# Two images per unit with the width split over partitions, diffusion state in PSUM, and corner sums made by TensorE

**Trace summary.** The page is one execution under the profiler, slowest core; times in us unless marked ns, Lnnn a source line. Parts: engine busy times, 40 slices in busy tenths (PEclk is TensorE's granted clock), DMA queues, the critical chain, the costliest instruction groups (busy, mean ns, idle before and its releaser), DMA issues.

```text
span 1075.6 us, 7428 instructions
## 1 busy us (share of the span) xinstructions
PE 615.5 (57%) x2314; PEld 399.7 (37%) x2314; DVE 673.3 (63%) x685; ACT 214.2 (20%) x577; POOL 629.0 (58%) x588
## 2 busy tenths in 40 slices
PE   1987999459894678958843567423222322322233
PEld 1773443123684344425323433323222322322233
DVE  6799999843888676959796446543344334334433
ACT  2721000031623223143222411200000000000000
POOL 0000000004888777877787777777777777777773
PEclk9997999769996878987985597655555555555555
DMA  6331000054222233233222583333333333333331
GB/s 217 127 114 53 0 0 1 0 104 114 85 75 73 79 93 93 78 89 92 84 84 88 134 253 103 93 107 103 107 97 106 107 98 107 102 107 98 106 107 56
DMA packets 58144, 100.35 MB, mean 93 GB/s; under 512 B 10168, under 2 KB 39040, under 8 KB 57856
## 3 DMA queue, kind: packets, MB, share of 16 engines
q0 software_dynamic: 27648, 75.53, 23.7%
q1 hardware_dynamic: 30464, 24.42, 8.4%
HBM read 79.13 MB, written 20.78 MB: 93 GB/s over the span
## 4 chain that ended last, share of the span: by engine, by line
POOL 58%; issue 20%; DVE 12%; PE 6%; DMA 2%; ACT 2%; SPq 1%; POOLq 0%; DVEq 0%
POOL pixels L378 57%; PE acc L1037 3%; DVE rsum L434 2%; SPq L351 1%; DVE shared L586 1%; DVE shared L576 1%; DMA table<-scratch 1%; DVE h_pad L597 1%; DVE shared L556 1%; PE acc L1005 1%; DVE shared L580 1%; PE acc L959 1%; DMA x<-x_in 0%; DVE scratch L415 0%; DVE scratch L430 0%
## 5 line engine op out<-in xcount | busy, mean ns | idle before, releaser
L378 POOL DMA_INDIRECT pixels<-table,index_now x576 | 626.8, 1088 | 180.2 <-issue 171.8
L748 DVE TENSOR_TENSOR pixels<-pixels,side 128x2304 f32<-128x2304 f32 (+1 forms) x64 | 148.2, 2315 | 258.1 <-DMA pixels<-table,index_now 257.9
L1056 PE MATMUL side<-const,sums 128*128 128x128 f32 x320 | 74.1, 387 | 353.5 <-DVE sums L761 327.5
L1037 PE MATMUL acc<-shared,const 128*128 128x512 f32 x400 | 197.9, 640 | 24.9 <-DVE shared L576 24.9
L1056 PEld LDWEIGHTS side<-const,sums 128*128 128x128 f32 x320 | 53.2, 199 | 370.3 <-issue 237.1
L370 POOL COPY index_now<-index 128x72 uint32 x8 | 2.0, 250 | 251.1 <-DMA table<-scratch 251.1
L921 ACT ACTIVATE sampled_T<-side 128x384 f32<-128x384 f32 (+1 forms) x128 | 49.7, 433 | 405.4 <-PE side L1056 405.4
L1037 PEld LDWEIGHTS acc<-shared,const 128*128 128x128 f32 x400 | 78.8, 205 | 130.8 <-issue 110.3
L1064 PEld LDWEIGHTS side<-filt,sampled_T 128*128 128x128 f32 x640 | 126.5, 296 | 0.0
L1064 PE MATMUL side<-filt,sampled_T 128*128 128x64 f32 x640 | 126.0, 374 | 0.0
L755 DVE TENSOR_TENSOR pixels<-pixels 128x1152 f32<-128x1152 f32 x64 | 86.9, 1358 | 8.3 <-ACT pixels L910 6.3
(11 more groups left out here) (158 smaller groups left out, 744.8 us busy)
## 6 DMA issues: line engine op xcount, KB each, us to landing
table<-corner_w SPq DMA_DIRECT2D x8, 1225.0 KB
pixels<-table,index_now POOLq DMA_INDIRECT x576, 2.8
table<-scratch SPq DMA_DIRECT2D x16, 528.0 KB, 10.4
x<-x_in SPq DMA_DIRECT2D x2, 1024.0 KB, 7.2
out_dram<-x SPq DMA_DIRECT2D x16, 128.0 KB
const<-const_in SPq DMA_DIRECT2D x1, 641.0 KB, 6.0
xn_next<-bn_in SPq DMA_DIRECT2D x1, 384.0 KB, 7.3
off_w<-offw_in SPq DMA_DIRECT2D x1, 288.0 KB, 7.0
```

The costliest lines, as they stand in the source:

```text
L378: pool.indirect_dma_start(out=pixels[:, w % COLS, k, :], out_offset=None, in_=table, in_offset=bass.IndirectOffsetOnAxis(ap=index_now[:, o ...
L748: dve.tensor_tensor(quads[:, 0:cells, :], quads[:, 0:cells, :], weights[:, 0:cells].unsqueeze(2).to_broadcast([P, cells, C]), ALU.mult)\
L1037: pe.matmul(bank(t, "pde", i), eye, prod[:, prod_slot(n, j), :], start=j == 0, stop=j == PRODS - 1)\
L1056: ins = pe.transpose(turned[:, r, (i - a) * P:(i - a + 1) * P], sums[:, j % 2, i * P:(i + 1) * P], eye)
```

**Old kernel.**

| | before |
|---|---|
| time, median of 3 runs | 1075.31 us (1075.18 to 1075.54) |
| the profiled execution's own time | 1077.43 us |
| its span in the profile | 1075.6 us |
| TensorE matmul busy | 615.5 us (57%) |
| VectorE busy | 673.3 us (63%) |
| ScalarE busy | 214.2 us (20%) |
| GpSimd busy | 629.0 us (58%) |
| mean granted TensorE clock | 0.726 |
| first and last gather issued, from the span's start | 252.8 and 1059.6 us |
| chain of work that ended last | GpSimd 58%, issue 20%, VectorE 12%, TensorE 6% |

**Reference program.**

```python
x = x + L0(_gn(x))          # _gn: group norm, 32 groups of 2 channels
x = x + L1(_gn(x))

# L0, on s0 = h = h0 = fsrc (normalised x)
g  = relu(_bn(_dwconv(h, wg), ...));  g1 = relu(_bn(_dwconv(h, wg1), ...))   # depthwise 3x3
gy, gx = _sobel(h)                                                            # reflected edges
Dx = 1.0 / (gy * gy / LAM2 + 1.0);  Dy = 1.0 / (gx * gx / LAM2 + 1.0)
ux = 0.5 * (roll(g, 1, axis=2) - roll(g, -1, axis=2))
vy = 0.5 * (roll(g1, 1, axis=3) - roll(g1, -1, axis=3))
Ax, Ay, Bx, By, E = g * DT, g1 * DT, Dx * DT, Dy * DT, (ux + vy) * DT
D = 1.0 / (1.0 + 2.0 * Bx + 2.0 * By)
for _ in range(5):
    prev = h
    h = D * (c0 * h0 - 2.0 * E * h + cm_x * roll(h, 1, axis=2) + cp_x * roll(h, -1, axis=2)
             + cm_y * roll(h, 1, axis=3) + cp_y * roll(h, -1, axis=3))
    h = h + D * (2.0 * DT) * fsrc
    h0 = prev
return relu(_bn(h, ...))

# L1: a 3x3 convolution gives each pixel 9 offsets and 9 masks; each of the 9 taps is sampled
# bilinearly (4 corners of 64 channels) at its moved place
wi = conv(x, w_offset) + b_offset
sampled = (v00 * (1 - dy) * (1 - dx) + v01 * (1 - dy) * dx + v10 * dy * (1 - dx) + v11 * dy * dx) * mask
out = einsum('bkcp,fck->bfp', col, w)
```

**Change tried.** The kernel is laid out anew. There are four units of two images. A unit's 128 partitions hold side (left or right half of the width), image and row, and 16 columns of 64 channels (1024 elements) lie along them. So there are still 64 gathered columns of 128 partitions, 16 for each unit. Unit 0's first layer runs alone; the first layer of each next unit is spread over the 16 columns of the unit before it. Shifts over the middle of the image, over rows and over channels are matrix products with 25 constant 128 x 128 matrices (identity, moved, swapped, negated and so on).

- Diffusion: the state stays in PSUM. VectorE makes five products of a half unit (512) each and TensorE adds them, shifted, into the target, along with the force term; VectorE also seeds the target with `c0` times the state before.
- Columns: VectorE only weighs the corners (and writes them to another tile); the two halvings are gone, and for each pair of taps TensorE adds the four corners by four matrix products with the identity, which also turn them.
- Five gather buffers instead of four; the gathers stand written out instead of in a loop, and read the indices in place.

Sizes and order:

```diff
-IMGS = P // H
-TILES = B // IMGS
-WC = W * C
+IMGS = 2
+UNITS = B // IMGS
+SIDES = 2
+WS = W // SIDES
+WC = WS * C
...
+HEAD = ("sum1 centre1 square1 scale1 turn grad den conv-0 log conv-1 seed conv-2 conv-3 pq own da coef init "
+        "pde-0 pde-1 pde-2 pde-3 pde-4 final sum2 centre2 square2 scale2 "
+        "turn2a off-0 samp-0 turn2b off-1 samp-1").split()
+
+BESIDE = ("sum1 centre1 square1 scale1", "turn grad den conv-0", "log conv-1 seed conv-2", "conv-3 pq own da",
+          "coef init", "pde-0", "pde-1", "pde-2", "pde-3", "pde-4", "final sum2 centre2", "square2 scale2",
+          "turn2a off-0", "samp-0 turn2b off-1", "samp-1", "")
+ORDER = [(0, piece) for piece in HEAD]
+for u in range(UNITS):
+    for w in range(WS):
+        ORDER.append((u, f"column-{w}"))
+        if u + 1 < UNITS:
+            ORDER += [(u + 1, piece) for piece in BESIDE[w].split()]
```

The column on VectorE and on TensorE (`mm` is a plain matmul):

```diff
-                dve.tensor_tensor(quads[:, 0:cells, :], quads[:, 0:cells, :],
-                                  weights[:, 0:cells].unsqueeze(2).to_broadcast([P, cells, C]), ALU.mult)\
...
-                dve.tensor_tensor(px[:, :, 0:2 * C], px[:, :, 0:2 * C], px[:, :, 2 * C:4 * C], ALU.add)\
...
-                dve.tensor_tensor(sums[:, j % 2, 0:K2 * C].rearrange("p (k c) -> p k c", c=C),
-                                  px[:, :, 0:C], px[:, :, C:2 * C], ALU.add).then_inc(s_sums, 1)
...
+                dve.tensor_tensor(weighted[:, col % 2, :, 0:K2, :].rearrange("p q k c -> p k q c"),
+                                  pixels[:, col % NB, :, :].rearrange("p k (q c) -> p k q c", c=C),
+                                  weights.unsqueeze(3).to_broadcast([P, K2, 4, C]), ALU.mult).then_inc(s_weighted, 1)
...
-                for i in range(a, b):
-                    ins = pe.transpose(turned[:, r, (i - a) * P:(i - a + 1) * P],
-                                       sums[:, j % 2, i * P:(i + 1) * P], eye)
-                ins.then_inc(s_part, 1)
...
+            def column(col):
+                pe.wait_ge(s_weighted, col + 1)
+                for r, (a, b) in enumerate(PARTS):
+                    if col:
+                        pe.wait_ge(s_sT, (col - 1) * len(PARTS) + r + 1)
+                    for k in range(a, b):
+                        for q in range(4):
+                            ins = mm(turned[:, r, (k - a) * P:(k - a + 1) * P],
+                                     weighted[:, col % 2, q, 2 * k:2 * k + 2, :].rearrange("p k c -> p (k c)"),
+                                     eye, q == 0, q == 3)
+                    ins.then_inc(s_part, 1)
+                if col:
+                    filtered(col - 1)
```

One diffusion step on TensorE:

```diff
-                    for j in range(PRODS):
...
-                        pe.matmul(bank(t, "pde", i), eye, prod[:, prod_slot(n, j), :],
-                                  start=j == 0, stop=j == PRODS - 1)\
...
+            def step(u, m):
...
+                for h in range(2):
+                    pe.wait_ge(s_seeded, 2 * n + h + 1)
...
+                    mm(T[h], eye, wc(half(force, h)))
...
+                pe.wait_ge(s_prod, 4 * n + 1)
+                mm(T[0], eye, part(0, 0))
+                across(T[0], eye, part(0, 1), -1)
+                across(T[0], eye, part(0, 2), 1)
+                pe.wait_ge(s_prod, 4 * n + 2)
+                mm(T[0][:, 1:, :], eye, part(0, 3)[:, 0:last, :])
+                mm(T[0][:, 0:last, :], eye, part(0, 4)[:, 1:, :])
+                mm(T[1][:, 0:1, :], eye, part(0, 3)[:, last:, :])
+                mm(T[1][:, last:, :], swap, part(0, 4)[:, 0:1, :])
...
+                pe.wait_ge(s_prod, 4 * n + 4)
+                mm(T[1], eye, part(1, 0))
+                across(T[1], eye, part(1, 1), -1)
+                across(T[1], eye, part(1, 2), 1, stop=True).then_inc(s_h, 1)
```

The convolution, of which a unit has four:

```diff
+            def depthwise(u, q):
+                wait_bank_empty(u, "conv", q)
+                mm(bank(u, "conv", q).rearrange("p (w n) -> p w n", n=2 * C), eye,
+                   every_col(bn_shift[:, 0:2, :].rearrange("p g c -> p (g c)"), 4), True)
+                for i in range(2):
+                    slot = 2 * q + i + 1
+                    dst = bank(u, "conv", q)[:, i * 4 * C:(i + 1) * 4 * C]
+                    for dh in range(3):
+                        w3 = conv_w[:, dh, :, :].rearrange("p a b -> p (a b)")
+                        mm(dst, xT[:, slot, dh, :], w3[:, 0:4 * C])
+                        mm(dst[:, 0:2 * C], xT[:, slot - 1, dh, :], w3[:, 4 * C:6 * C])
+                        ins = mm(dst[:, 2 * C:], xT[:, slot + 1, dh, :], w3[:, 6 * C:8 * C], stop=i == 1 and dh == 2)
+                ins.then_inc(s_full, 1)
```

More of the change, by code:

```diff
@@ L57 @@
[L57 to L125, removed]
+PARTS = ((0, 4), (4, TAP_PAIRS))
+NB = 5
+TABLE_DMAS = 2 * IMGS * SIDES
+NAMES = ("ones", "minus", "up", "eye", "down", "left_up", "left", "left_down", "right_up", "right", "right_down",
+         "diff", "diff2", "smooth", "smooth_neg", "diff_in_left", "diff_at_left", "diff_in_right", "diff_at_right",
+         "smooth_neg_in_left", "smooth_neg_at_left", "smooth_in_right", "smooth_at_right", "swap", "swap_neg")
@@ L175, in build_program @@
[L175 to L179, removed]
+        x1 = [sb(f"x1_{u}", [P, WC]) for u in range(UNITS)]
+        xn = sb("xn", [P, WC])
+        xn2 = sb("xn2", [P, WS + 2, C])
+        xT = sb("xT", [P, SLOTS, 3, P])
+        gates = sb("gates", [P, WS, 2, C])
@@ L199, in build_program @@
[L199 to L203, removed]
+        scalars = sb("scalars", [P, 3])
+        one, b_const, log_const = (scalars[:, i:i + 1] for i in range(3))
+        pos_int = sb("pos_int", [P, HCOLS * 2 * K2], i32)
+        corner_w = sb("corner_w", [P, 2, WS, K2 * 4])
+        index = sb("index", [P, UNITS * WS * K2], u32)
@@ L334, in _ @@
[L334 removed]
+            for u in range(1, UNITS):
+                load_x(u)
             sp.wait_ge(s_zeros, 1)
@@ new lines, in store @@
+            def store(u, g):
+                sp.wait_ge(s_x2, u * GROUPS_U + g + 1)
+                cols = slice(g * COLS * C, (g + 1) * COLS * C)
+                for s in range(SIDES):
+                    sp.dma_start(out_dram[u * 64:(u + 1) * 64, s * WC + g * COLS * C:s * WC + (g + 1) * COLS * C],
+                                 x1[u][s * 64:(s + 1) * 64, cols]).then_inc(s_store, 16)
+            write_table(0)
+            for u in range(UNITS):
+                for g in range(GROUPS_U):
+                    if g == 2 and u + 1 < UNITS:
+                        write_table(u + 1)
+                    store(u, g)
@@ new lines, in products @@
+            def products(n, m, h, a, b):
+                dve.tensor_tensor(prod[:, h, a:b, :], coef[:, a:b, h * HALF:(h + 1) * HALF],
+                                  source(m, h).unsqueeze(1).to_broadcast([P, b - a, HALF]), ALU.mult)\
+                   .then_inc(s_prod, 1)
+            def step(u, m):
+                n = u * STEPS + m
+                for h in range(2):
+                    if m == 0:
+                        dve.wait_ge(s_full, full(u, "h", h))
+                        dve.wait_ge(*emptied(u, "coef", 7))
+                    else:
+                        dve.wait_ge(s_prod, 4 * n - 2 * (1 - h))
+                    before = source(m, h) if m == 0 else target(m, h)
+                    dve.tensor_tensor(target(m, h), half(c0, h), before, ALU.mult).then_inc(s_seeded, 1)
+                if m:
+                    dve.wait_ge(s_h, 2 * n - 1)
+                products(n, m, 0, 0, 3)
+                products(n, m, 0, 3, 5)
+                if m:
+                    dve.wait_ge(s_h, 2 * n)
+                products(n, m, 1, 3, 5)
+                products(n, m, 1, 0, 3)
@@ new lines, in final @@
+            def final(u):
+                for h in range(2):
+                    dve.wait_ge(s_h, 2 * (u * STEPS + STEPS - 1) + h + 1)
+                    dve.tensor_tensor(wc(target(0, h)), wc(target(0, h)), every_col(bn_scale[:, 2, :], HCOLS),
+                                      ALU.mult).then_inc(s_y, 1)
+                for h in range(2):
+                    dve.wait_ge(s_shifted, 2 * u + h + 1)
+                    dve.scalar_tensor_tensor(half(x1[u], h), target(0, h), 0.0, half(x1[u], h), ALU.max, ALU.add)\
+                       .then_inc(s_layer, 1)
@@ L770, in _ @@
-            dve.memset(den_const[:, :], 4.5)
-            dve.memset(one[:, :], 1.0).then_inc(s_sums, COLS)
-            dve.memset(sums[:, :, K2 * C:TAP_PAIRS * P], 0.0)
-            in_order(dve, "weigh column", piece, column)
-            add_group(TILES - 1, GATHER_GROUPS - 1)
+                    scale2(u)
+                elif name == "turn2a":
+                    turned_slots(u, "turn2", TURN_A, "dve")
+                elif name == "turn2b":
+                    turned_slots(u, "turn2", TURN_B, "dve")
+                elif name == "samp":
+                    sampling(u, i)
+                elif name == "column":
+                    column(u, i)
@@ L780, in _ @@
+            for u, part in ORDER:
```

(165 more changed lines are left out.)

1155 lines of the change are left out of this document (478 added, 677 removed).

**After the run.** The edit cost 23.7% of the run time.

The changed kernel takes 1332.04 us (median, 1324.77 to 1336.15) against 1075.53 us of the kernel before beside it: the ratio is 1.2373, with a 95% interval of 1.2348 to 1.2399. It is 257 us slower.

A forecast was written before the change was run, and what follows sets the result against it. TensorE was to become the limit, 343 us a unit against 185 of gathers: head 215, three overlapped stretches 1,090, last 16 columns 185, tail 15, sum 1,505; predicted 1,500 us, range 1,380 to 1,610.

The forecast's parts named there:

- the price of a 128-wide and a 256-wide matmul: Plain float32 matmuls on TensorE, two instructions each: 0.39 us for 128-wide, 0.60 for 256-wide.
- the convolution: Part of each unit's first layer on TensorE, put at 37 us.
- a column's 20 matmuls: Plain 128-wide matmuls of one column on TensorE, put at 7.7 us, where 5 transposes took 1.2 us.
- columns with filter: TensorE's column matmuls and filter: 9.2 us a column, 148 us for a unit's 16 columns.
- the first layer and offsets: Each unit's first layer on TensorE, offsets, norms and the rest included, put near 195 us.
- the offsets: Offsets within each unit's first-layer work on TensorE, put at 18 us.
- the remaining pieces: First-layer work on TensorE: steps 62 us, coefficients and own sums 32, gradients 11, turns 15, norms and the rest 20.
- waits and clock: Allowance of about 20 us added to TensorE's 343 us in the overlapped stretches.
- The head: Unit 0 alone: 195 us plus some 20 for norms and the table, about 215, 40 less than before.
- The last columns and the tail: Kernel's end: the last 16 columns at the gather rate, 185 us, then a tail of 15 us.
- Two readings of the kernel before: First layer's longest stretch bound by TensorE, busy 73 of 80 us; TensorE half idle beside the gathers.
- The way to the other side: Corner matmuls as one 0.23 us instruction, other matmuls shrinking alike, TensorE under the gathers: about 945 us; faster had 0.05.

**Why the prediction was right or wrong.**

**Direction and main cause: right.** The change makes the kernel 257 us slower because it moves work from VectorE and ScalarE to TensorE as plain float32 matmuls, and TensorE's list then sets most of the time in which a unit's 16 columns run beside the next unit's first layer. TensorE's busy time over the whole kernel grew by 542 us, from 615.5 to 1157.9: the columns (corner sums or transposes, and filter) from 200 to 450, all the rest from 415 to 708. In the profile after, such a unit takes 317.4 us with TensorE busy 285.5; its gathers would need 180. Leaving out two thirds of the gathers there left the time at 1330.6 us. Leaving out TensorE's sums of two of the five products in each diffusion step, 83 us of its busy time over the four units, cut 84 us from the whole.

The load has two parts, and the first layer with its offsets is the larger, 174 of the 285.5 us in a unit; the columns have 111. With the corner sums alone put back to VectorE and transposes the unit took 276.5 us and the kernel 1220.9, still 13% slower than before. With the first layer thinned on TensorE alone (in the three later units only the first product of most of its sums, so the result is incomplete) and the corner sums kept, the unit took 252.6 us and the kernel 1141.1. With both, 238.9 and 1111.7. So the TensorE work taken off in that last kernel holds 79 us of a unit's 317 and 220 us of the whole; its TensorE was busy 683.5 us, not far above the 615.5 before the change, and its time came to within 36 us of the kernel before.

Of the 137 us by which a unit exceeds its gathers, 59 remain in that kernel, in which TensorE and VectorE were each busy about 146 of 239 us and spent most of the rest waiting for each other (TensorE's 91 idle us all ended with a result of VectorE). Giving the next unit's indices out sooner, with its pieces packed closer, did not shorten either kernel (1347.9 us for the full one, 1149.5 for the relieved one). The likely holder of the 59 us is the handing over between the two engines in fixed order; what each piece of it costs was not shown.

**The step that failed: the price of a 128-wide and a 256-wide matmul.** The mechanism was right and a size was off. The prediction took a plain 128-wide float32 matmul (two instructions) as 0.39 us and a 256-wide one as 0.60 us, by dividing the busy time of a row by its count. Those rows came from the convolution, which issues one matmul at a time from three source lines. The timeline of the kernel before shows what that does (start, duration, instruction; x2 is one matmul):

```profile
54.77 0.60 PE L959 MATMUL acc<-conv_w,shared 128*128 128x256 f32 x2
55.21 0.38 PE L961 MATMUL acc<-conv_w,shared 128*128 128x128 f32 x2
55.43 0.39 PE L964 MATMUL acc<-conv_w,shared 128*128 128x128 f32 x2
55.65 0.60 PE L959 MATMUL acc<-conv_w,shared 128*128 128x256 f32 x2
```

From start to start the matmuls take 0.44, 0.22 and 0.22 us: each row's busy time also holds the end of a matmul that overlaps the next one. The row of 512-wide products, issued in long runs, has that end hidden, and its 0.93 us was close: 22 such rows in one run took 9.94 us, 0.90 us a matmul. The Trainium skill, "Perfetto Trace Analysis", section "Identifying the Most-Contended Engine", says that the busy share of matmuls is not a good measure of how close a kernel is to its best, because pipelined instructions look smaller in the trace. The caution fits these lines but the direction does not: the profile shows 0.38 us for a matmul that costs 0.22 us of pitch.

In the changed kernel a column's 20 matmuls, put at 7.7 us, take 4.63 us at a granted clock of 1.00 and 7.31 us after a wait, at a mean of 0.62 (start, duration, instruction, the idle time before it):

```profile
646.06 7.31 PE L725 MATMUL banks<-const,weighted 128*128 128x128 f32 x40 [7.06 <-DVE weighted L542]
653.21 1.23 PE L725 MATMUL banks<-filt,sampled_T 128*128 128x64 f32 x10
...
672.02 4.63 PE L725 MATMUL banks<-const,weighted 128*128 128x128 f32 x40
```

The sum, term by term, for an overlapped unit: columns with filter were put at 148 us and measured 111 (91.5 and 19.6); the first layer and offsets were put at 195 and measured 174, in which the convolution was put at 37 and is about 26 (21.7 of products, and 8 of the 12 rows of 6.2 us that add constants), while the offsets were put at 18 and are 26, and the remaining pieces, put at 140, are about 122, which was not taken apart; waits and clock were put at 20 and are 32. That is 363 against 317, and over the three stretches 1,090 against 945: 145 of the 173 us by which the sum of 1,505 lies above the measured span. The head was put at 215 us and the first weighting came at 220.4. The last columns and the tail were put at 200 us and took 166.3, because about 25 of the last unit's 144 gathers had run ahead, at 1.25 us each.

**What the prediction left out.** Its sum takes each microsecond of TensorE's work as a microsecond of the unit. In the diffusion steps that holds: putting the corner sums back to VectorE and transposes took 19.8 us of TensorE's work from the five slots with steps, and they got 19.8 us shorter. Elsewhere it does not: in the other eleven slots 55 us of work went and 21 us were gained. Over the unit TensorE's unchanged work took 20 us longer, with the mean granted clock down from 0.90 to 0.81, and 13 us more of waiting appeared.

**Two readings of the kernel before were loose, and no term rests on them.** The stretch of its first layer that was called bound by TensorE, busy 73 of 80 us, has VectorE busy for 76 of the same 80. The change relieved VectorE there: the first gather, now after the first layer of two images in place of four, came 54 us sooner, with VectorE busy 72 us in the time up to it in place of 205, and TensorE 172 in place of 194. And TensorE, called half idle beside the gathers, was busy 57 of 200 us in the row named, so it was idle for more than two thirds.

**The way to the other side** was that a corner matmul would run as one instruction like the old transposes. It does not here: 1,280 corner matmuls are 2,560 rows, 371.3 us, or 0.29 us each as a mean over both clock levels.

**What to carry to other kernels.**

Work that costs little on an engine with time to spare is dear on the engine that will end last: VectorE's two halvings, 2.1 us a column, were saved at the price of 15 more matmuls on TensorE. Take a matmul's price from the starts of neighbours in a timeline, not from a row's busy time over its count, unless the row is one long run. After relieving an engine, look for what the relief exposes: waits that its work had covered, a lower clock, and the other engines' list.

**What the runs showed of the hardware that was not expected.**

While TensorE ran the offsets (72 rows of 54 and 27 elements) it was busy without a gap, with 20.00 of 20 us, and yet the mean granted clock was 0.57, mostly the lower of its two levels (1.2 and 2.4 GHz). In the stretch ahead it had been idle for part of the time, busy 12.8 of 20 us at a mean clock of 0.83. The next column's 40 rows then took 7.35 us, as after a wait.

```profile
780.00:800.00 20.00, 12.82 (x67) 10.91 (x68) 8.08 (x15) 2.57 (x6) 0.00 (x0) 0.83 0.44 108
800.00:820.00 20.00, 20.00 (x108) 20.00 (x108) 4.20 (x11) 0.23 (x1) 2.83 (x3) 0.57 0.07 20
820.00:840.00 20.00, 18.60 (x104) 17.22 (x103) 6.10 (x13) 3.14 (x6) 15.12 (x16) 0.72 0.36 106
```

Gathers were cheaper beside the changed kernel: 947 ns on average and at most 1,422, where the kernel before had 1,088 and up to 3,022 with a median of 946 in both. VectorE was busy 34% of the span in place of 63%; that this is the reason was not tested.
